# Attention with 32-row products: four score banks instead of three, three single guard banks instead of two double ones, one maximum instruction per guard product

**Trace summary.** The page is one execution under the profiler, slowest core; times in us unless marked ns, Lnnn a source line. Parts: engine busy times, 40 slices in busy tenths (PEclk is TensorE's granted clock), DMA queues, the critical chain, the costliest instruction groups (busy, mean ns, idle before and its releaser), DMA issues. The chain is left out here.

```text
span 3262.2 us, 60779 instructions
## 1 busy us (share of the span) xinstructions
PE 2777.9 (85%) x22767; PEld 1535.5 (47%) x22770; DVE 2369.5 (73%) x3332; ACT 2019.7 (62%) x4011; POOL 694.6 (21%) x599
## 2 busy tenths in 40 slices
PE   1899999994499999998689966759599999999398
PEld 1444444442244444443467744535344444444266
DVE  2788878875588888886566656756588888885587
ACT  1578778874278778787345532225377877877254
POOL 2122222210322222220321112314312222220132
PEclk9899989985599999998799978968789999997599
DMA  5322222200222222220200011100222222220100
GB/s 142 111 82 91 79 76 92 72 12 7 97 75 89 79 85 83 82 72 2 66 13 1 1 45 59 60 30 2 97 72 82 82 82 82 82 72 11 41 1 13
DMA packets 56017, 197.52 MB, mean 61 GB/s; under 512 B 6901, under 2 KB 26237, under 8 KB 55733
## 3 DMA queue, kind: packets, MB, share of 16 engines
q1 hardware_dynamic: 55732, 193.73, 18.2%
HBM read 127.09 MB, written 66.63 MB: 59 GB/s over the span
## 5 line engine op out<-in xcount | busy, mean ns | idle before, releaser
L761 DVE TENSOR_REDUCE L_partmax<-L_guard 128x2 f32<-128x804 f32 x1536 | 1480.4, 994 | 316.8 <-PE L_guard L574 284.5
L715 ACT ACTIVATE L_probs<-L_score 128x512 f32<-128x512 f32 (+1 forms) x2688 | 1364.1, 565 | 395.9 <-PE L_score L589 387.2
L607 PE MATMUL L_o_ps<-L_probs,L_vx 128*32 128x256 f32 (+1 forms) x9984 | 858.1, 418 | 15.9 <-issue 15.6
L589 PE MATMUL L_score<-L_qs,L_kst 32*128 32x256 f32 (+1 forms) x4992 | 778.0, 348 | 15.2 <-ACT L_probs L715 15.2
L574 PE MATMUL L_guard<-L_kst,L_qg 32*128 32x402 f32 x3072 | 694.3, 470 | 55.8 <-DMA L_kst<-key_stacks 41.7
L589 PEld LDWEIGHTS L_score<-L_qs,L_kst 32*128 32x128 f32 (+1 forms) x4992 | 490.9, 191 | 474.8 <-ACT L_probs L715 206.5
L574 PEld LDWEIGHTS L_guard<-L_kst,L_qg 32*128 32x128 f32 x3072 | 293.8, 195 | 194.6 <-DVE L_partmax L761 84.0
L607 PEld LDWEIGHTS L_o_ps<-L_probs,L_vx 128*32 128x32 f32 (+1 forms) x9984 | 205.0, 111 | 236.5 <-issue 137.2
L1459 ACT ACTIVATE e_gated<-e_g_ps 128x512 f32<-128x512 f32 x224 | 133.9, 598 | 262.2 <-PE e_g_ps L1371 261.9
L860 POOL CAST L_tqh<-L_tq 128x256 fp32r<-128x256 f32 x96 | 38.8, 405 | 1184.3 <-ACT L_tq L693 1183.9
L1526 DVE TENSOR_TENSOR e_hid<-e_gated,e_l_ps 128x512 f32<-128x512 f32 x224 | 154.2, 688 | 150.9 <-PE e_l_ps L1371 143.7
(11 more groups left out here) (335 smaller groups left out, 3257.4 us busy)
## 6 DMA issues: line engine op xcount, KB each, us to landing
L_kst<-key_stacks SPq DMA_DIRECT2D x96, 800.5 KB, 4.4
key_stacks<-L_khigh SPq DMA_DIRECT2D x48, 800.5 KB, 6.3
L_ctxT<-in_ctxT SPq DMA_DIRECT2D x24, 800.5 KB, 4.6
key_stacks<-L_klow SPq DMA_DIRECT2D x24, 800.5 KB, 7.5
w_ctxT<-in_ctxT SPq DMA_DIRECT2D x8, 800.5 KB, 6.5
e_w_stage<-in_L_experts SPq DMA_DIRECT2D x8, 768.0 KB, 4.3
w_ctxn<-in_ctx SPq DMA_DIRECT2D x8, 768.0 KB
key_stacks<-ones_line SPq DMA_DIRECT2D x6, 800.5 KB
```

The costliest lines, as they stand in the source:

```text
L589: done = nc.tensor.matmul(ps[0:chunk_rows(c), (c - 2 * i) * S:(c - 2 * i + 1) * S], kst[s % G][rows, keys(c)], qs[s % 2][rows, :], start=T ...
L607: last = nc.tensor.matmul(o_ps[32 * j:32 * j + 32, 0:S], vx[0:rows, g * J + j, c, :], probs[place][0:rows, c % 2, :], start=c == 0, stop=c ...
L715: nc.scalar.activation(probs[unit % PROBS][0:rows, :, :].rearrange("p c q -> p (c q)")[:, 0:wide], score_ps[n % SBANKS][0:rows, 0:wide], A ...
L761: nc.vector.tensor_reduce(partmax[:, q, 2 * half:2 * half + 2, run], bank(n)[:, :].rearrange("p (a w) -> p a w", a=2)[:, :, 0:RUN], axis=A ...
```

**Starting point.**

- time, median of 3: 3279.81 us (3271.66 to 3293.34)
- profiled execution: 3263.96 us, span 3262.2 us
- TensorE matmul busy: 2777.9 us (85%)
- VectorE busy: 2369.5 us (73%)
- ScalarE busy: 2019.7 us (62%)
- mean granted TensorE clock: 0.877 of full speed
- maxima of guard pairs, VectorE line 761: 1536, 1480.4 us busy, 994 ns each
- guard products, TensorE line 574: 3072, 694.3 us busy, 55.8 us idle before them
- scores, TensorE line 589: 4992, 778.0 us busy, 15.2 us idle before them, for ScalarE's exponentials
- exponentials, ScalarE line 715: 2688, 1364.1 us busy, 565 ns each

**Reference program.**

```python
def _L0_xcond_ref(query, key, value, tau, delta, Wq, bq, Wk, bk, Wv, bv, Wo, bo):
    q = _split_heads(query @ Wq.T + bq)      # (8, 16, 256, 8)
    k = _split_heads(key @ Wk.T + bk)        # (8, 16, 1601, 8)
    v = _split_heads(value @ Wv.T + bv)
    scores = jnp.einsum('bhqd,bhkd->bhqk', q, k)
    scores = scores * tau[:, :, None, None] + delta[:, None, None, :]
    scores = scores / jnp.sqrt(jnp.asarray(DK, scores.dtype))
    p_attn = jax.nn.softmax(scores, axis=-1)
    x = jnp.einsum('bhqk,bhkd->bhqd', p_attn, v)
    x = x.transpose(0, 2, 1, 3).reshape(query.shape[0], -1, H * DK)
    return x @ Wo.T + bo
...
x = x + _L0_xcond_ref(_layernorm(x, axis=-1), ctx_1024, ctx_1024, condB_tau[:, None], fside_BxS2_0, ...)
```

**Patch.** The fourth score bank comes out of the guard banks: four banks of 512 columns (two doubles) become three singles. Each guard product waits for its own bank, signals by itself and gets its own maximum instruction of 402 columns. The head of guard product k is now `k % 4`; `GUARD_HALF` is gone. The products per period are 5, 5, 4, 5, 5, 4, 4 instead of 4, 6, 4, 6, 4, 4, 4 (pairs 2, 3, 2, 3, 2, 2, 2), and the count starts in period 5. The places of TensorE's program order stay: two products, two products, the rest.

```diff
-SBANKS, GPAIRS = 3, 2
+SBANKS, GBANKS = 4, 3
...
-GUARD_SHARE = [2, 3, 2, 3, 2, 2, 2]
+GUARD_SHARE = [5, 5, 4, 5, 5, 4, 4]
 TURN = PERIODS - 2
 AHEAD = sum(GUARD_SHARE[TURN:])
+GUARDS = J * QT * len(RUNS)
...
-GUARD_HALF = [0, 1, 0, 1, 0, 1, 0, 1, 0, 0, 1, 0, 1, 1, 0, 1]
...
 def guard_place(k):
-    half = GUARD_HALF[k]
-    n = GUARD_HALF[:k].count(half)
-    return half, n % len(RUNS), n // len(RUNS)
+    return k % J, k // J % len(RUNS), k // J // len(RUNS)
...
-        guard_ps = [psum(f"guard{i}", [P, 1024]) for i in range(GPAIRS)]
+        guard_ps = [psum(f"guard{i}", [P, 512]) for i in range(GBANKS)]
...
             def guard_bank(n):
-                if n >= GPAIRS:
-                    pe.wait_ge(guard_taken, n - GPAIRS + 1)
+                if n >= GBANKS:
+                    pe.wait_ge(guard_taken, n - GBANKS + 1)
                 return bank(n)
...
-                half, run, q = guard_place(k)
+                r, run, q = guard_place(k)
                 n = GUARD_RING[s, k]
                 ps = guard_bank(n)
-                for a in range(2):
-                    rows = head(2 * half + a)
-                    last = nc.tensor.matmul(ps[:, 512 * a:512 * a + RUN], qg[s % 2][rows, q * P:(q + 1) * P],
-                                            kst[g][rows, RUNS[run]:RUNS[run] + RUN], start=True, stop=True)
-                last.then_inc(guard_filled, 1)
+                nc.tensor.matmul(ps[:, 0:RUN], qg[s % 2][head(r), q * P:(q + 1) * P],
+                                 kst[g][head(r), RUNS[run]:RUNS[run] + RUN], start=True, stop=True).then_inc(guard_filled, 1)
...
                     scores(s, i, 2)
-                    for k in ks[0:1]:
+                    for k in ks[0:2]:
                         guard(to, k)
...
-                    for k in ks[1:2]:
+                    for k in ks[2:4]:
                         guard(to, k)
...
-                    for k in ks[2:]:
+                    for k in ks[4:]:
                         guard(to, k)
...
-                nc.vector.tensor_reduce(partmax[:, q, 2 * half:2 * half + 2, run], bank(n)[:, :].rearrange("p (a w) -> p a w", a=2)[:, :, 0:RUN],
-                                        axis=AX.X, op=ALU.max).then_inc(guard_taken, 1)
+                nc.vector.tensor_reduce(partmax[:, q, r, run:run + 1], bank(n)[:, 0:RUN], axis=AX.X, op=ALU.max).then_inc(guard_taken, 1)
```

More of the change, by code:

```diff
@@ L49 @@
 assert all(b - a <= RUN for a, b in zip(RUNS, RUNS[1:])) and RUNS[-1] + RUN == L and RUN % 2 == 0
-GUARD_SHARE = [2, 3, 2, 3, 2, 2, 2]
+GUARD_SHARE = [5, 5, 4, 5, 5, 4, 4]
 TURN = PERIODS - 2
 AHEAD = sum(GUARD_SHARE[TURN:])
+GUARDS = J * QT * len(RUNS)
 PIECES = [0, 1, 3, 4]
-GUARD_HALF = [0, 1, 0, 1, 0, 1, 0, 1, 0, 0, 1, 0, 1, 1, 0, 1]
-GUARDS = len(GUARD_HALF)
-assert sum(GUARD_SHARE) == GUARDS == J // 2 * QT * len(RUNS) and sum(GUARD_HALF) * 2 == GUARDS
+assert sum(GUARD_SHARE) == GUARDS
 def guards_in(s, i):
@@ L127, in rings @@
                 score[s, J * i + h] = len(score)
+            s2, i2 = next_scores(s, i)
+            for h in (0, 1) if s2 < STEPS else ():
+                score[s2, J * i2 + h] = len(score)
             to, first, past = guards_in(s, i)
@@ L132, in rings @@
                 guard[s + 1, "R"] = len(guard)
-            s2, i2 = next_scores(s, i)
-            for h in (0, 1) if s2 < STEPS else ():
-                score[s2, J * i2 + h] = len(score)
             for name in side_items(s, i):
@@ L450, in bank @@
         def bank(n):
-            return guard_ps[n % GPAIRS]
+            return guard_ps[n % GBANKS]
         def last_score(s):
```

**Predicted.** The prediction took TensorE, busy 78.7 of 80 us in attention, to set the end. It summed 3280 + 92 - 15 and some partly hidden waiting to about 3350 us, with 3235 to 3440 holding 8 times in 10.

**Outcome.** The edit cost 14.5% of the run time.

The kernel after takes 3754.69 us (3749.94 to 3764.74, 3 runs), the kernel before 3279.81 us: a ratio of 1.1447, 95% interval 1.1375 to 1.1519. It is 475 us slower; the forecast was 70. Every ratio leaves out runs more than 1.5% above the fastest of their kernel, while medians and ranges are over all runs.

The account below looks back on a forecast made before the run.

Parts of the forecast that it names:

- The fourth score bank: In attention, it can directly give back little: the scores' matmuls idled only 15.2 us for ScalarE in the whole run.
- the two causes: In attention, guard products and scores collide on heads, 92 us over 96 steps; VectorE works 1.6 to 2.5 us more per step.
- eight times 0.12 us is about 1 us per step, 92 us: Periods 1 to 4 of a step: eight of fourteen blocks collide, each taking 0.56 us instead of 0.44, over 96 steps.
- a possible gain: TensorE in attention: clock staying at 0.98 fits 843 instead of 784 matmuls into 80 us; 60 us off, about 3220.
- VectorE near 95%: VectorE in attention: two small maxima cost 0.1 to 0.16 us more than one large, 1.6 to 2.5 us per step of 20.
- The small maximum: VectorE's guard maximum over 402 elements should take about 0.58 us, against 0.994 for one over 804.
- some waiting partly hidden: With three single guard banks TensorE is only one and a half pairs ahead; waiting partly hidden under collisions, not sized separately.

**Why the prediction was wrong.**

- **The direction and the two causes were right.** The forecast was slower, because the new numbering of heads makes guard products (the first computation of the scores, for the maximum) and the scores beside them meet on the same 32 rows in eight of a step's fourteen blocks, and because VectorE and TensorE are coupled more tightly. Both were measured. With the heads alone set apart in the kernel after, the time fell from 3754.69 to 3395.32 us; with the heads alone made to collide in the kernel before, it rose from 3283.36 to 3647.43. That is 359 and 364 us: the main cause of the 475 us is the colliding heads, whichever way it is taken out.

- **The step that failed: "eight times 0.12 us is about 1 us per step, 92 us".** The collisions were priced as the time that they add to TensorE's blocks, at the full clock. At that clock one block with a collision took 0.18 us more, but a whole step only 0.5 us more (17.8 to 18.3 us in the shortest one, with the heads made to collide in the kernel before), since blocks had been waiting for VectorE anyway. About 50 of the 364 us are this direct cost. The rest is that TensorE keeps half its clock for far longer: in the first attention layer the low stretches last 3 to 10 us in the kernel before, 34 to 75 with the eight collisions put into it, and 37 to 65 in the kernel after. There a step of 19.1 us at the full clock takes 29.3 at half clock. From the mean granted clock (two levels, so half-clock time is twice one minus the mean, times the span) the kernel before has 2 x 0.123 x 3262.2 = 802 us at half clock, the kernel after 2 x 0.249 x 3752.9 = 1869 us, idle stretches included.

- **The clock stood in the forecast only as a possible gain.** The rows that it was read from, 0.98 with 843 matmuls against 0.91 with 784 in 80 us, say just as well what can be lost. In both kernels the clock falls at the same place, about 5 or 6 us after the maximum is folded into the queries (at 466.80 and 472 before, 451.80 and 458 after). TensorE has short pauses there, 0.23 us for ScalarE's exponentials ahead of 471.25 and 0.31 ahead of 472.06 before, 0.19 us for VectorE ahead of 456.19 after; but the kernel before has the same two pauses, 0.24 and 0.31 us, ahead of 492.86 and 493.67, where the clock did not fall. Before, the clock returned soon. In these two kernels the collisions change its return, not the place of its fall, and a price per block cannot see that. The Trainium skill, "TensorE: Matmul & The Clock Gate", Part 1, says that "the default state is throttled, and activity releases the throttle". The two levels agree with this trace (0.50 and 1.00); the release does not come with busy time alone, since TensorE was busy 64.6 of 65 us at 0.50.

- **"VectorE near 95%" and the coupling.** The small maximum was sized rightly (0.58 forecast, 0.571 us measured), but two per pair alone cost the kernel before only 25 us (3302.15 against 3276.84). What mattered is the ring of guard banks, which TensorE fills in turn and VectorE empties: giving the kernel after, with its heads set apart, four single guard banks and three score banks, in place of three and four, took it from 112 us above the kernel before to 23 below (3395.32 to 3248.92 us), part of it through the clock again (mean 0.842 to 0.860 in its runs with three guard banks, 0.863 to 0.888 with four). The forecast "some waiting partly hidden" had no term for this. The number of products per period was not it: with the old one the time was 3405.0 us.

- **The fourth score bank was sized rightly, as far as the runs show.** The forecast gave it 15 us, all of TensorE's idle time ahead of the scores for ScalarE; that idle time went from 15.2 us to 0.0. The score bank was not tried by itself. What the forecast left out is the price of taking its room from the guard banks.

- **Left open.** Why the clock stays low is not settled. Four collisions cost 71 to 98 us (late in the step) or 89 to 131 (early), eight cost 364, so it is not a share per collision, and where they stand decides less than I thought. More full-depth work did not bring the clock back: with one more product of all 128 rows per period the kernel after took 4493.22 us and had a stretch of 202 us at half clock; but such a product also shares its rows with every product beside it, so that run added collisions as well as work. In the kernel after all six returns in the first layer come 1 to 4 us after the start of a projection of the keys (128 rows, 512 columns), which one step in four has, while the smaller projection of the queries passed each time at half clock; in the kernel before seven of ten returns follow that smaller one. So the low stretches of the kernel after last until a step with keys, but no run moved the projections, and whether they bring the return is not shown.

**What to carry to other kernels.**

Where products of 32 rows run side by side, the order of the row groups is part of the design: a renumbering that keeps every instruction's place can still undo it, so check which rows stand next to which. When the granted clock is near an edge, as shown by short falls that come back, do not price a slower stretch of TensorE by its own length alone; read from the rows what a step costs at half clock and give that case a chance of its own. A ring of single banks needs enough of them for a whole pair to be written while the pair before is read: here the exchange of a score bank for a fourth guard bank was worth 135 us, while the fourth score bank could give back only the 15 us of TensorE's idle time ahead of the scores.

**What the runs showed of the hardware.**

- TensorE can stay at half clock for 65 us while 99% busy (64.61 of 65 us), and for 202 us in the kernel with added full-depth products (201.22 busy).
- A block in which scores and a guard product meet on the same 32 rows took 0.62 us to the values, one in which they lie on different rows 0.44, both at the full clock.
- A product of all 128 rows and 402 columns put between products of 32 rows cost 0.36 us of a step at the full clock ((21.6 - 19.1) / 7), twice the 0.17 us that I had estimated. It starts 0.38 us ahead of the 32-row guard products behind it, and these, of 402 columns too, the same 0.38 us ahead of the values.
- Two maxima of 402 elements in place of one of 804 cost VectorE 7% more busy time (1590.5 against 1480.4 us) and, taken alone, the kernel 0.8%.
